# Fewer, unequal chunks for the second step's maxima, and the first adjacency products moved within the logits loop

### Which function is being tuned?

```python
def _top_p_attention(X, W1, W2, W3):
    q = X @ W1.T @ W2.T
    k = X @ W3.T
    probs = jax.nn.softmax(q @ k.T / TAU, axis=-1)
    idx = jnp.argsort(-probs, axis=-1)
    sp = jnp.take_along_axis(probs, idx, axis=-1)
    keep_sorted = jnp.cumsum(sp, axis=-1) - sp < TOP_P
    ...
    A = probs * mask
    return A / jnp.maximum(A.sum(-1, keepdims=True), 1e-12)
...
for n in range(STEPS):                    # 2 steps
    A = _top_p_attention(Xa, W1, W2, W3)
    Xf = R @ Xf                           # R: adjacency with identity, rows scaled to sum 1
    Xa = A @ Xa
    Z = Z + Xf @ U1[n].T + Xa @ U2[n].T
```

### What was edited?

The second step's three banks are cut into 19, 16 and 9 chunks in place of 20, 20 and 14: 44 chunks a tile, 352 candidates a row. The first step's adjacency products no longer follow the logits of each tile from the second on: eight of them follow the logits of tiles 1, 2, 3, 5, 6, 7, 9 and 10, and three come after the last logits. The row sums on VectorE and the scaled copies on ScalarE are put in the same order.

```diff
-BANK_CHUNKS = ((4, 4, 3), (20, 20, 14))
+BANK_CHUNKS = ((4, 4, 3), (19, 16, 9))
...
+PRODUCT_BEHIND = {1: 0, 2: 1, 3: 2, 5: 3, 6: 4, 7: 5, 9: 6, 10: 7}
+PRODUCTS_LEFT = (8, 9, 10)
...
-            logits(1, 0)
-            for i in range(1, T):
+            for i in range(T):
                 logits(1, i)
-                adj_product(0, i - 1)
-            adj_product(0, T - 1)
+                if i in PRODUCT_BEHIND:
+                    adj_product(0, PRODUCT_BEHIND[i])
+            for i in PRODUCTS_LEFT:
+                adj_product(0, i)
...
             for i in range(T):
                 exps(1, i)
+                if i in PRODUCT_BEHIND:
+                    product_copy(PRODUCT_BEHIND[i])
+            for i in PRODUCTS_LEFT:
                 product_copy(i)
...
             for i in range(T):
                 maxima(1, i)
-                if i >= 1:
-                    row_sum(i - 1)
+                if i in PRODUCT_BEHIND:
+                    row_sum(PRODUCT_BEHIND[i])
             open_bracket(1, 0)
-            row_sum(T - 1)
+            row_sum(8)
             bisect(1, 0, 0)
+            row_sum(9)
+            row_sum(10)
             bisect(1, 0, 1)
```

### What does the profiler show before the change?

The page is one execution under the profiler, slowest core; times in us unless marked ns, Lnnn a source line. Parts: engine busy times, 40 slices in busy tenths (PEclk is TensorE's granted clock), DMA queues, the critical chain, the costliest instruction groups (busy, mean ns, idle before and its releaser), DMA issues. The chain is left out here.

```text
span 468.3 us, 7210 instructions
## 1 busy us (share of the span) xinstructions
PE 325.8 (70%) x2096; PEld 266.5 (57%) x2096; DVE 318.2 (68%) x1490; ACT 149.7 (32%) x352; POOL 115.5 (25%) x147
## 2 busy tenths in 40 slices
PE   2996589879899995997000499985333799999500
PEld 1443378779566773797000399963123499999400
DVE  5689686760899997999996999928741254554203
ACT  2364443624233444311000144543010055555300
POOL 1021000000000011522000005100377077777750
PEclk9998698989999998899555589985655899999955
DMA  8970000000000000000960000000014888710005
GB/s 282 414 316 22 1 1 3 1 3 1 1 2 1 2 1 1 2 1 25 411 253 1 2 0 2 2 8 1 18 52 139 199 276 276 260 66 21 19 17 179
DMA packets 15113, 38.42 MB, mean 82 GB/s; under 512 B 2947, under 2 KB 9718, under 8 KB 12628
## 3 DMA queue, kind: packets, MB, share of 16 engines
q1 hardware_dynamic: 11476, 31.44, 18.2%
q10 hardware_dynamic: 832, 3.56, 3.2%
q0 software_dynamic: 2752, 2.84, 2.1%
HBM read 31.06 MB, written 8.57 MB: 85 GB/s over the span
## 5 line engine op out<-in xcount | busy, mean ns | idle before, releaser
L1091 DVE MAX8 cand<-psum 128x8 f32<-128x26 f32 (+5 forms) x715 | 79.5, 191 | 4.8 <-PE psum L488 4.6
L488 PE MATMUL psum<-t_a,t_q 128*128 128x512 f32 x132 | 56.6, 572 | 8.5 <-ACT probs L713 8.2
L509 PEld LDWEIGHTS psum<-g,adj 128*128 128x128 f32 (+3 forms) x484 | 55.5, 188 | 1.9 <-issue 0.2
L509 PE MATMUL psum<-g,adj 128*128 128x129 f32 (+6 forms) x484 | 55.8, 275 | 0.0
L872 ACT ACTIVATE adj<-psum,probs 128x96 f32<-128x96 f32 x128 | 36.6, 336 | 52.2 <-PE psum L672 49.6
L753 ACT ACTIVATE p_t<-psum 128x1280 f32<-128x1280 f32 x22 | 27.2, 1236 | 72.6 <-PE psum L522 72.6
L522 PE MATMUL psum<-cs,probs 128*128 128x128 f32 (+1 forms) x242 | 36.1, 307 | 20.5 <-DVE probs L1185 10.6
L488 PEld LDWEIGHTS psum<-t_a,t_q 128*128 128x128 f32 x132 | 24.5, 196 | 35.3 <-issue 25.0
L522 PEld LDWEIGHTS psum<-cs,probs 128*128 128x128 f32 (+1 forms) x242 | 31.1, 157 | 22.7 <-DVE probs L1178 11.5
L404 POOL TENSOR_TENSOR g<-g,a 128x128 f32<-128x128 f32 x11 | 5.3, 479 | 142.6 <-ACT a L726 142.6
L713 ACT ACTIVATE probs<-psum,negmax 128x1354 f32<-128x1354 f32 x22 | 30.5, 1386 | 26.9 <-DVE negmax L1094 26.9
(11 more groups left out here) (194 smaller groups left out, 477.5 us busy)
## 6 DMA issues: line engine op xcount, KB each, us to landing
adj<-in_ew SPq DMA_DIRECT2D x14, 1024.0 KB, 6.4
adj<-in_adj_t SPq DMA_DIRECT2D x1, 6770.0 KB
slot_x<-p_t SPq DMA_DIRECT2D x1, 3168.0 KB, 32.1
probs<-slot_x ACTq DMA_DIRECT2D x4, 792.0 KB, 9.1
p_t<-in_ew SPq DMA_DIRECT2D x2, 1024.0 KB, 5.0
g<-token_y SPq DMA_DIRECT2D x2, 512.0 KB, 4.5
g<-in_x SPq DMA_DIRECT2D x1, 704.0 KB, 4.8
a<-in_x SPq DMA_DIRECT2D x2, 256.0 KB, 4.3
```

Of the source, the lines that this page charges most:

```text
L488: nc.tensor.matmul(ob[:, c0:c0 + w], t_q[:, i * P:(i + 1) * P], t_a[:, c0:c0 + w], start=True, stop=True).then_inc(s_lg[n], 1)
L509: last = nc.tensor.matmul(ob[0:m, 0:D + 1 - n], adj[0:rows(c), c, i * P:i * P + m], v[0:rows(c), c, :], start=(c == 0), stop=(c == T - 1))
L1091: V.max(cand[:, i, 8 * k:8 * k + 8], ob[:, c0 + w * c // parts:c0 + w * (c + 1) // parts])
```

### How fast was the old version?

| what | before |
|---|---|
| median of 3 runs | 468.51 us (468.11 to 470.15) |
| the profiled execution's own time | 470.08 us |
| its span in the profile | 468.3 us |
| TensorE matmul busy | 325.8 us (70%) |
| VectorE busy | 318.2 us (68%), of it 79.5 us the maxima over chunks of both steps |
| ScalarE busy | 149.7 us (32%) |
| GpSimd busy | 115.5 us (25%) |

### What was predicted before the run?

VectorE was taken to bound the second step from first logits to masks. Savings of 7.3 us (maxima), 4.6 and 3.7 us (search passes) and 0.4 us (reductions, exponentials) sum to 16.0 us; forecast 452.5 us, range 450 to 456.

### What happened to the run time?

Change in run time: -3.4%.

The kernel takes 453.0 us (451.61 to 453.41) against 468.94 us (468.11 to 470.15), medians of four runs each: ratio 0.966, 95% interval 0.9637 to 0.9682, so 15.9 us less by the medians. The two profiled executions differ a little more (spans of 451.1 and 468.3 us), because the one of before took 470.08 us, 1.1 us above its median.

A forecast was written before the change was run, and what follows sets the result against it.

The forecast's parts named there:

- A chunk costs 66 ns besides its columns: VectorE's second-step maxima: ten fixed costs a tile go, 0.66 us a tile, 7.3 us for 11 tiles.
- the same slope: VectorE's maxima and bisection: about 1.04 ns a column, from some 360 ns for 344 columns.
- The search is narrower: VectorE's search: 55 bisection and 44 picking passes, each 80 columns or 83 ns narrower, save 4.6 and 3.7 us.
- the reductions and the last exponentials: Reductions over the candidates and last exponentials, after the second step's maxima: some 0.4 us less.
- It all reaches the end: Second step, first logits to masks: the whole sum of 16.0 us lies on the path.
- TensorE with a product in every tile takes 4.8 to 5.2 us, so the three moved products give it time to catch up: Loop of the maxima: VectorE at 4.6 us a tile would outrun TensorE; moved products leave it 2.6 us in two gaps.
- No wait is left in the loop: Loop of the maxima: with the two gaps and the second set of banks, no wait was expected to be left.
- A search repeated over all 1354 columns, because a chunk held eight values above a row's cut, would end the gain, at 35 to 40 us a tile: VectorE's search, strongest way to a slower kernel: one tile repeated, ending at about 490 us; chance of slower 0.12.

### Why was the prediction right?

The forecast was 452.5 us with a range of 450 to 456; measured were 453.0 us. The main cause: VectorE sets the time from the second step's first logits to its masks, and its way through that stage became 15.9 us shorter (132.34 us to 116.42 us from the first maximum to the flags, which mark behind the search the rows that have to be searched again). With the chunk counts changed alone and the adjacency products in their old order, the kernel took 452.57 us, ratio 0.9661 to the kernel before, the same as the whole change; with the products moved alone and 54 chunks kept, it took 469.64 us, ratio 0.9998, no gain that can be measured.

- **A chunk costs 66 ns besides its columns: held.** Ten chunks fewer in each of 11 tiles were put at 7.3 us; the loop of the maxima fell by 7.39 us (58.00 to 50.61), a tile from 5.28 to 4.61 us. With the products in their old order it fell by 7.20 us; the difference is mostly two row sums that the change puts behind the loop. The maxima of one tile show the price directly: the same 1354 columns took 4.97 us in 54 chunks and 4.31 us in 44, so 66 ns a chunk, which leaves 1.04 ns a column. The Trainium skill, page "Vector Engine (DVE) Microarchitecture Reference", section "Measured stream behaviour on trn2", gives 1.0417 ns a column plus about 75 ns an instruction for built-in operations with one or two sources; the slope of 1.04 ns agrees, the fixed part is 66 ns for these maxima, and the measurement decides. The prediction had the same slope from a misread row: it said that the shortest and the longest time, for 88 and 432 columns, differ by some 360 ns in the maxima as in the bisection, but they differ by 378 ns (610 less 232) and by 570 ns (871 less 301). It is the median bisection pass less the shortest, 658 less 301, that gives 357 ns for 344 columns.
- **The search is narrower: held.** 99 passes by 83 ns, with the reductions and the last exponentials, were put at 8.7 us; the stretch from the last row sum in the loop to the flags fell by 8.53 us, and by 8.68 us with the products in their old order. The median bisection pass went from 658 to 574 ns. One small term came mostly from elsewhere: the pause for the last exponentials went from 2.41 to 1.95 us, but with the chunks changed alone only to 2.34 and with the products moved alone to 2.01, so it was the new order that shortened it. More than half of the gain thus lies in instructions that the diff does not show, because their width follows from the number of chunks.
- **It all reaches the end: held.** TensorE still waits 19.79 us for the flags, where it waited 33.75, so no other work took over the stage.
- **TensorE with a product in every tile takes 4.8 to 5.2 us, so the three moved products give it time to catch up: this step failed.** Unbroken, a pair of logits and product takes TensorE 4.73 us. The rows of before hold no unbroken pair: from the third tile on all logits had first waited 0.2 to 0.8 us for ScalarE, and the durations in them, 2.54 and 2.62 us, overlap when the work runs back to back. Against VectorE's 4.61 us TensorE loses 0.12 us a tile. It enters the loop about 3 us ahead; with the fewer chunks and the old order this lead, from the start of a tile's logits to the start of its maxima, shrank from 2.97 to 1.90 us over eight tiles and was never used up. The move saved no time that can be measured; in the two gaps TensorE waited 1.76 and 1.80 us for ScalarE. The forecast did not suffer, because no term of its sum stood on this step. No harm came of the move either: it made TensorE begin the second step's values 7.4 us later (183.35 against 175.91 us), within the wait for the flags.
- **No wait is left in the loop: held but for 0.16 us.** One tile's maxima stretched from 4.31 to 4.47 us.
- **A search repeated over all 1354 columns, because a chunk held eight values above a row's cut, would end the gain, at 35 to 40 us a tile: the mechanism held, the size did not.** With the same 44 chunks spread as 17, 17 and 10 over the banks two tiles were searched again, and the kernel took 566.41 us. That is 113 us for two tiles, some 56 us each. The repeats themselves took 42.3 and 40.5 us, of which VectorE was busy for 33; the nine passes of 1.63 us are 14.7 us of that, so the small steps and short pauses between them were counted too low. Behind them came 18.8 and 11.2 us in which VectorE stood without instructions, which the estimate left out altogether.

### What carries over to other kernels?

Where an engine works through many short instructions, price one as a fixed part and a part by columns, from two widths of the same operation in the profile; then look for every later instruction whose width follows from their number, which here was worth more than the instructions taken away. A kernel that falls back on a costly path for rare data has its speed set by the data at the edge: the same number of chunks gave 453 us or 566 us, depending only on which columns shared a chunk. Before reordering another engine's work to keep it out of the way, take its unbroken pace and its lead from the trace; a pace read from rows with waits in them is too slow.

### What did the runs show that was not expected?

In the kernel with the 44 chunks spread as 17, 17 and 10, VectorE stood idle for 18.84 us behind the first repeated search, with nothing that the profile shows to wait for. The view of the DMA queues of that kernel, first for 284.5 to 304.5 us, which is that gap, then for 246 to 276 us, the repeated bisection itself:

```profile
DMA packets 7, 0.06 MB, mean 3 GB/s; under 512 B 0, under 2 KB 0, under 8 KB 0
...
q14 instruction: 7, 0.06, 0.9%
```

```profile
DMA packets 0, 0.00 MB, mean 0 GB/s; under 512 B 0, under 2 KB 0, under 8 KB 0
```

In the gap seven blocks of instructions are fetched, one about every 2.5 us, and nothing else moves; in the loop none is. So the gap is most likely the passage over the code of the tiles that are not repeated, at the pace at which that code is loaded. That was not tried by itself.

The second is a full-row mask that takes more than twice its usual 1.62 us in four of the five traces, beside a wide addition of GpSimd. In the kernel after the change, by the timeline of all engines:

```profile
265.51 2.96 POOL L429 TENSOR_TENSOR g<-g,bs 128x1408 f32<-128x1408 f32 x1
...
266.12 3.78 DVE L1191 SCALAR_TENSOR_TENSOR probs<-t_a,cut,probs 128x1354 f32<-128x1354 f32 x1
```

GpSimd ends at 268.47 us and the mask 1.43 us later, as if it had done almost all of its work only then. In the kernel before it is the same mask with the same addition (281.35 to 284.31 us, mask to 285.73). The Trainium skill, page "SBUF — State Buffer", section "SBUF: two separate sides", describes the port that VectorE and GpSimd share as an exclusive lock held for a whole instruction, also against a VectorE operation with two SBUF inputs; the trace agrees, with 2.2 us lost on this mask. The kernel with the chunks changed alone shows the other order: there the mask started first (265.15 us, the addition 265.46), took 1.78 us, and it was the addition that stretched, from 2.96 to 4.29 us. The next mask started at 268.58 us while the addition was still running, and it too ended 1.43 us after the addition did (269.75 and 271.18 us).
